# Query fold of layers 1 and 3: standing and moving operands exchanged, results transposed back

### What does this kernel compute?

```python
q_hk  = (hidden_q @ Wq.T).reshape(b, s, 16, 128)
q_big = einsum('bshk,hkq->bshq', q_hk, w_kc_q)        # 192 per head
q_r   = einsum('bshq,hqr->bhsr', q_big, W_qr)         # 64 per head
k_r   = einsum('bld,hdr->bhlr', kv_rope, W_kr)
scores = einsum('bhsr,bhlr->bhsl', q_r, k_r)
ctx_c = einsum('bhsl,bld->bhsd', softmax(scores), kv_rope)
out   = einsum('bhsd,hkd->bshk', ctx_c, w_kc_kv).reshape(b, s, 2048) @ Wo.T
```

### What was edited?

Before, a head's query weights stood in the array (two column halves c of 128 x 128) and G moved over them by 64 columns: 2 matmuls a head. Now G of a head stands (128 x 64), on array columns 0 to 63 for even and 64 to 127 for odd heads, and the head's query weights move over it by 256 columns, read as two runs of 128 with a stride of two elements: 1 matmul a head. The results lie transposed, so ScalarE copies each bank to a new SBUF array `AT`, TensorE transposes that back into the same bank in four 128 x 128 transposes a group (`query_turn`), and ScalarE and VectorE make the high and low parts from it as before; the low part is now one instruction of 512 columns a group, not two of 256. In both layers all four groups of the fold come ahead of the transposes of the choice and all four turns behind them. The diff, whole:

```diff
--- before.py
+++ after.py
@@ -1415,12 +1415,12 @@
     W = NT * E
     EX = E + E // 2 if small else E
     XB = (NT + 1) // 2
-    SOON = 2 if capacity else 0
     links = [0]
     with ExitStack() as ctx:
         sb, ps = arrays_of(nc, ctx, f"ro{layer}")
         wqr, wkr, kckv, wo, kcq, wq = (weights[name] for name in ("wqr", "wkr", "kckv", "wo", "kcq", "wq"))
         F, G = sb("F", [CQ, H, 2, DC]), sb("G", [128, H, DC])
+        AT = sb("AT", [128, 4, 512])
         cwx, cwT = sb("cwx", [128, NT, EX]), sb("cwT", [EX, T])
         cw = cwx[:, :, 0:E]
         gw = sb("gw", [128, 2, E])
@@ -1435,6 +1435,9 @@
         lgv = lg[:, 0:W].rearrange("p (t e) -> p t e", t=NT)
         norm = Norm(K, ctx)
 
+        def own(a, g):
+            return a[:, 2 * g:2 * g + 2].rearrange("p a c z d -> p (a c z d)")
+
         def wide(col):
             return col[:, :, None].to_broadcast([128, NT, E])
 
@@ -1492,11 +1495,20 @@
 
                 def query_fold(g):
 
+
                     pe.wait_ge(kept.sem, kept.at(8 + g + 1))
-                    for h in range(4 * g, 4 * g + 4):
-                        for c in range(2):
-                            at = (h % 4) * 128 + c * DC
-                            last = nc.tensor.matmul(bank[:, g, at:at + DC], wq[:, h, c::2], G[:, h, :], start=True, stop=True)
+                    for i in range(2):
+                        for z in range(2):
+                            h = 4 * g + 2 * i + z
+                            last = nc.tensor.matmul(bank[64 * z:64 * z + 64, g, i * D:(i + 1) * D].rearrange("p (c n) -> p c n", c=2), G[:, h, :],
+                                                    wq[:, h, :].rearrange("p (n c) -> p c n", c=2), start=True, stop=True)
+                    last.then_inc(folded.sem, 1)
+
+                def query_turn(g):
+
+                    pe.wait_ge(kept.sem, kept.at(12 + g + 1))
+                    for i in range(4):
+                        last = nc.tensor.transpose(bank[:, g, i * 128:(i + 1) * 128], AT[:, g, i * 128:(i + 1) * 128], K.ident[:, :])
                     last.then_inc(folded.sem, 1)
 
                 pe.wait_ge(first.sem, first.at(32))
@@ -1532,19 +1544,19 @@
                             last = nc.tensor.matmul(cum[:, t * E:(t + 1) * E], before[:, 1, :], sel[:, o, :],
                                                     start=False, stop=t == NT - 1 and o == t - 1, skip_group_check=True)
                     last.then_inc(counted.sem, 1)
-                for g in range(SOON):
+                for g in range(4):
                     query_fold(g)
                 pe.wait_ge(chosen.sem, chosen.at(1))
                 for t in range(NT):
                     nc.tensor.transpose(ct[0:EX, t // 4, t % 4 * 128:(t % 4 + 1) * 128], cwx[:, t, :], K.ident[:, :]).then_inc(turned.sem, 1)
-                for g in range(SOON, 4):
-                    query_fold(g)
+                for g in range(4):
+                    query_turn(g)
 
             @block.scalar
             def _(act):
                 def query_high(g):
-                    act.wait_ge(folded.sem, folded.at(10 + g + 1))
-                    fold_high(nc, K, g, bank[:, g, :]).then_inc(high.sem, 1)
+                    act.wait_ge(folded.sem, folded.at(14 + g + 1))
+                    nc.scalar.copy(own(K.Ah, g), bank[:, g, :]).then_inc(high.sem, 1)
 
                 norm.scalar(act)
                 for g in range(2):
@@ -1567,12 +1579,13 @@
                 for g in range(4):
                     act.wait_ge(folded.sem, folded.at(6 + g + 1))
                     nc.scalar.copy(K.Bt[:, 2 * g:2 * g + 2, :].rearrange("p h o -> p (h o)"), bank[:, g, :]).then_inc(kept.sem, 1)
-                for g in range(SOON):
-                    query_high(g)
+                for g in range(4):
+                    act.wait_ge(folded.sem, folded.at(10 + g + 1))
+                    nc.scalar.copy(AT[:, g, :], bank[:, g, :]).then_inc(kept.sem, 1)
                 for n, (a, b) in enumerate(((0, 512), (512, T))):
                     act.wait_ge(turned.sem, turned.at(b // 128))
                     nc.scalar.copy(cwT[:, a:b], ct[0:EX, n, 0:b - a]).then_inc(copied.sem, 1)
-                for g in range(SOON, 4):
+                for g in range(4):
                     query_high(g)
 
             @block.vector
@@ -1631,7 +1644,7 @@
                 dve.nop().then_inc(chosen.sem, 1)
                 for g in range(4):
                     dve.wait_ge(high.sem, high.at(g + 1))
-                    fold_low(nc, K, g, bank[:, g, :]).then_inc(low.sem, 1)
+                    nc.vector.tensor_tensor(own(K.Al, g), bank[:, g, :], own(K.Ah, g).bitcast(F32), ALU.subtract).then_inc(low.sem, 1)
         norm.end()
     loaded.base += 48
     scored.base += 1
@@ -1643,7 +1656,7 @@
         counted.base += 2
     first.base += 32
     rest.base += 64
-    for c, n in ((xturned, XB), (xcopied, 2 * XB), (xlow, XB), (folded, 14), (kept, 12), (high, 4), (low, 4), (turned, NT), (copied, 2),
+    for c, n in ((xturned, XB), (xcopied, 2 * XB), (xlow, XB), (folded, 18), (kept, 16), (high, 4), (low, 4), (turned, NT), (copied, 2),
                  (stored, 32 if small else 16)):
         c.base += n
```

### Where does the old version spend its time?

One profiled execution on the slowest core, in us unless ns is written; L12 is line 12 of the kernel. 1 busy time (PEld: TensorE's weight loads), 2 busy tenths in 40 slices (PEclk: granted clock), 3 DMA queues, 4 the chain that ended last, 5 costly groups with the idle time before them and its releaser, 6 DMA issues. The chain is left out here.

```text
span 2555.2 us, 41778 instructions
## 1 busy us (share of the span) xinstructions
PE 2351.5 (92%) x14288; PEld 1618.1 (63%) x14288; DVE 1773.5 (69%) x2936; ACT 962.2 (38%) x1314; POOL 1470.6 (58%) x854
## 2 busy tenths in 40 slices
PE   5979999999899998899999999997878799999995
PEld 5645555555899986555555488995545555555563
DVE  6867777773399997677777426995777567777716
ACT  2213444442333332344444413332311244444425
POOL 2746888885055553388888803551200079898940
PEclk9988999999799998999999978997789899999997
DMA  7543535342444334244344154432100333535300
GB/s 253 193 150 89 122 88 122 88 111 95 142 123 114 108 107 105 62 97 115 96 114 96 31 174 101 118 101 72 50 25 1 85 91 91 120 90 119 80 25 15
DMA packets 113418, 254.16 MB, mean 99 GB/s; under 512 B 45334, under 2 KB 68358, under 8 KB 111968
## 3 DMA queue, kind: packets, MB, share of 16 engines
q1 hardware_dynamic: 113312, 252.76, 37.3%
HBM read 228.36 MB, written 24.35 MB: 99 GB/s over the span
## 5 line engine op out<-in xcount | busy, mean ns | idle before, releaser
L1064 DVE TENSOR_REDUCE at_mx<-at_pm 112x1 f32<-112x500 f32 x1152 | 722.5, 669 | 296.4 <-PE at_pm L876 295.6
L851 POOL TENSOR_TENSOR at_pp<-at_p 125x896 f32<-125x896 f32 x288 | 632.1, 2196 | 177.3 <-ACT at_p L1040 177.1
L1040 ACT ACTIVATE at_p<-at_sc 125x896 f32<-125x896 f32 x576 | 497.8, 916 | 603.0 <-PE at_sc L910 602.8
L921 PE MATMUL at_cx<-at_p,keys_v 125*64 125x448 f32 x2304 | 495.7, 551 | 0.0
L858 POOL TENSOR_TENSOR at_pp<-at_pp 125x896 f32<-125x896 f32 x192 | 405.7, 2113 | 11.5
L876 PE MATMUL at_pm<-keys_kr,at_qr 64*112 64x500 f32 x1152 | 290.1, 452 | 28.4 <-DVE at_mx L1064 19.0
L876 PEld LDWEIGHTS at_pm<-keys_kr,at_qr 64*112 64x112 f32 x1152 | 140.1, 173 | 225.8 <-DVE at_mx L1064 164.0
L921 PEld LDWEIGHTS at_cx<-at_p,keys_v 125*64 125x64 f32 x2304 | 140.2, 136 | 209.1 <-issue 169.5
L1899 POOL TENSOR_TENSOR ex_al<-ex_a,ex_ah 128x896 fp32r<-128x896 f32 x64 | 137.7, 2151 | 219.4 <-ACT ex_ah L1872 219.4
L901 PE MATMUL at_sc<-at_qh,keys_kh 64*125 64x448 f32 x1152 | 219.9, 369 | 0.0
L903 PE MATMUL at_sc<-at_ql,keys_kh 64*125 64x448 f32 x1152 | 216.9, 365 | 0.0
(11 more groups left out here) (309 smaller groups left out, 3773.6 us busy)
## 6 DMA issues: line engine op xcount, KB each, us to landing
keys_kr<-keys_turned_high SPq DMA_DIRECT2D x96, 375.0 KB, 8.8
keys_kh<-keys_turned_high SPq DMA_DIRECT2D x96, 375.0 KB, 5.1
keys_kl<-keys_turned_low SPq DMA_DIRECT2D x96, 375.0 KB, 7.2
keys_v<-keys_roped SPq DMA_DIRECT2D x48, 375.0 KB
ex_cx<-choice SPq DMA_DIRECT2D x32, 336.0 KB, 4.9
ex_cx<-choice SPq DMA_DIRECT2D x32, 224.0 KB, 4.3
ex_cx<-choice SPq DMA_DIRECT2D x16, 448.0 KB, 4.5
w_f<-in_Wg SPq DMA_DIRECT2D x32, 192.0 KB, 2.9
```

Of the source, the lines that this page charges most:

```text
L851: nc.gpsimd.tensor_tensor(pp[:, slot, :, :], p[:, 2 * i % SLOTS, :, :], p[:, (2 * i + 1) % SLOTS, :, :], ALU.add).then_inc(paired.sem, 1)
L921: last = nc.tensor.matmul(cx[64 * z:64 * z + 64, 0, 0:W], v[:, u, c, :], p[:, c % SLOTS, z, :], start=c == 0, stop=c == KC - 1)
L1040: nc.scalar.activation(p[:, c % SLOTS, :, :], sc[0:KP, c % 2, :, 0:W], ACT.Exp).then_inc(exped.sem, 1)
L1064: nc.vector.tensor_reduce(mx3[:, u, at:at + 1], pm[0:PW, m % 2, 0:MW], AX.X, ALU.max).then_inc(maxread.sem, 1)
```

### What were the times without the change?

| | us |
|---|---|
| median of 3 runs | 2563.64 (2559.27 to 2564.14) |
| the profiled execution's own time | 2557.0 |
| its span | 2555.2 |
| TensorE busy | 2351.5 (92%) |
| VectorE busy | 1773.5 (69%) |
| ScalarE busy | 962.2 (38%) |
| GpSimd busy | 1470.6 (58%) |
| mean granted TensorE clock | 0.943 |

### Did it help?

The kernel needs nearly the same time, 0.29% less.

| | before | after |
|---|---|---|
| median, 7 runs each, us | 2562.78 (2555.97 to 2564.14) | 2553.75 (2552.13 to 2556.98) |
| the profiled execution's own time | 2557.0 | 2552.13 |
| its span | 2555.2 | 2550.1 |
| TensorE busy | 2351.5 | 2352.7 |
| mean granted TensorE clock | 0.943 | 0.940 |

The ratio, of the means of the seven runs, is 0.9971, 95% interval 0.9959 to 0.9982: 7.4 us faster (0.0029 x 2562.8), between 4.6 and 10.5. The two medians lie 9.0 us apart, inside that interval.

A forecast was written before the change was run, and what follows sets the result against it. The prediction took the chain of TensorE's folds, ScalarE's copies and VectorE's last subtraction to end each block, ahead of the experts. Savings of 1.3 + 5.0 + 0.7 = 7.0 us gave 2556.8 us, range 2551.0 to 2562.5.

The forecast's parts named there:

- The stage ends on one chain: Folds' block: nothing overlaps TensorE's folds, ScalarE's copies and VectorE's last subtraction; the experts start only behind that chain.
- A pass of the new fold costs 0.105 us: Layer 0's query fold: 32 passes at the output fold's 0.105 us each, about 3.4 us in place of 7.65.
- Layer 0's block 1.3 us less: Layer 0: the last subtraction, after fold, transposes, turns and casts, ends at 689.7 instead of 691.0, 1.3 us less.
- Layer 1's block 5.0 us less: Layer 1: the block, which ended at 1549.0, gets 5.0 us shorter, taken between a rising-clock and a low-clock case.
- the case of 6.3: Layer 1: clock rises after about 3.4 us of the new fold; block ends near 1542.7, 6.3 us less.
- the case of a low clock: Layer 1: clock stays low, fold takes 6.8 us, turning 1.7 and 3.9; end near 1546.5, 2.5 us less.
- A clock already up when the experts open gives 0.7 more: Start of the experts, behind the block: a clock already up there may give 0.7 us more.
- The sum of 7.0: Whole kernel: 1.3 for layer 0, 5.0 for layer 1 and 0.7 at the experts' opening make 7.0 us saved.
- The way to the other side: Both folds: stride-two reads double a pass, costing 3.4 us more in layer 0, up to 6.8 in layer 1; time about 2566.

### Why the time fell by 7.4 us, and what the forecast had right and wrong

**The main cause.** The two blocks of folds, in which TensorE, ScalarE and VectorE form one chain ahead of the experts, became shorter by 1.6 us in layer 0 and by 6.6 us in layer 1, together 8.2. In both it is the form of the query fold that pays: about 5 us of the 8.2 come because the granted clock rises from 0.50 to 1.00 in the course of the new fold in layer 1, where the old one stayed at 0.50, and about 1.6 us in each layer because the new fold with its turns is shorter at the same clock. With the new form in the old order the kernel took 0.9974 of the time before (0.9962 to 0.9987), against 0.9971 with both; with the new order and the old form 1.0011 (0.9998 to 1.0025).

**Why the form is cheaper at the same clock.** The old fold loaded 128 x 128 query weights for every 64 moving columns. Its weight loads ran without a gap: 64 in 7.6 us, 0.119 each at full clock. Layer 0 of the kernel before:

```profile
681.86 7.62 PEld L1499 LDWEIGHTS ro_bank<-ro_G,fold_wq 128*128 128x128 f32 x64
682.00:689.60 7.60, 7.60 (x66) 7.47 (x64) 2.27 (x6) 2.55 (x5) 0.00 (x0) 1.00 0.12 25
```

(The second line is a stretch: its length, busy us of PE, PEld, DVE, ACT and POOL, the granted clock, DMA share, GB/s.) The new fold loads 64 columns and moves 256 of them at 0.11 us a pass, half as many passes. It needs two things. The standing side must be narrow: with the 256 columns cut into twice 128, the same 64 passes as of old took 3.8 us and not 7.65. And neighbouring passes must lie on different column halves: put on one half (which leaves half of the results out), they took 0.22 us each, the fold 7.4 us, and layer 0's block was 2.0 us longer than before the change. The page "TensorEngine Tiling (Array Packing)" of the Trainium skill, section "When to Use Tiling", names this very move for 64 moving columns, "swap + 2× column tiling" in its words; the runs agree, with that factor of two between one half and two. The page "TensorE: Matmul & The Clock Gate" of the Trainium skill, section "LDWEIGHTS (loading the stationary operand)", puts a load at its columns divided by 1.2, in ns, which would be 107 ns for 128 columns; the trace has 119 at full clock and 215 at the low level, and the measurement decides.

In layer 0, where the clock was up in either kernel, the fold saved 3.9 us and gave back 1.9 for the sixteen transposes that turn the results; with 0.1 less between its pieces, TensorE's part became 2.1 us shorter. Then 0.5 went to a longer tail: the last subtraction ended 1.9 us behind the last turn, and 1.4 behind the last pass of the old fold. What remained was 1.6.

**Why layer 1 gained four times as much: the clock.** There the old fold stood behind counting matmuls of 32 moving columns. The granted clock was 1.00 in them and 0.50 from some 0.2 us behind the fold's start to the end of the block, and the fold took 13.8 us (6.88 and 6.93). Layer 1 of the kernel before, the counting, the second half of the fold, and a stretch of each:

```profile
1527.88 4.77 PE L1532 MATMUL ro_cum<-ro_sel,ro_before 128*128 128x32 f32 x42
1540.65 6.93 PE L1499 MATMUL ro_bank<-ro_G,fold_wq 128*128 128x64 f32 x32
1527.90:1532.40 4.50, 4.50 (x43) 4.50 (x41) 0.00 (x0) 0.20 (x1) 0.00 (x0) 1.00 0.00 0
1540.70:1547.60 6.90, 6.88 (x33) 6.69 (x32) 0.83 (x3) 1.18 (x3) 0.00 (x0) 0.50 0.07 17
```

The new form also started at 0.50 but was at 1.00 some 3 us later, and the transposes and turns had the full clock too. That 5.9 us of the old fold's 13.8 were clock is shown by the run in which only layer 1's output fold was moved between the counting and the old query fold: the old fold then ran at 1.00 in 7.9 us. From its start to the experts' first matmul it was 12.2 us there and 18.8 before, so the low clock cost the old form 6.6 us. The same stretch of the new form is 10.6 us in layer 0, at full clock all through, and 12.2 in layer 1, so it cost the new form 1.6. The difference of 5.0 us is the clock's, and the other 1.6, as in layer 0, the form's. Every variant of the new form that was tried brought the clock up in the course of layer 1's fold (moves of 256 or 128 columns, one half or two, four groups in a row or two). Both old-form folds behind the counting left it down, the one with the whole 13.9 us in a row as well, though TensorE was busy all the time. The level fell within 0.3 us of the fold's start in either kernel, in the changed one just ahead of its first pass, so it was not the old form that brought it down (in the changed kernel the mean was 0.67 from 1532.8 to 1533.2 us, and the first pass came at 1533.13). Which property of the new form brings it back, the runs do not separate.

**What the forecast said, point by point.**

- *The stage ends on one chain, so what the fold saves shows up in the time.* Right: in the profiled executions the experts' first matmul came 2.3 us behind the last subtraction in both kernels.
- *A pass of the new fold costs 0.105 us, read off the output fold of the same form.* Right: 0.110 (32 loads in 3.53 us; to the end of the last pass the fold took 3.8).
- *Layer 0's block 1.3 us less.* Right, measured 1.6. ScalarE's casts came at a pace of 0.50 us and not 0.6.
- *Layer 1's block 5.0 us less, between 6.3 with a risen clock and 2.5 with a low one.* The mechanism was right, the size was off: the clock rose as it had in the output fold, which has the same form, and the case of 6.3 measured 6.6. The 5.0 held back 1.3 us for the case of a low clock, which did not come.
- *A clock already up when the experts open gives 0.7 more.* This step failed. The experts opened at 0.50 in the changed kernel in both layers, as they had before, and the low stretch at their start was about 4.7 us in layer 0 (3.2 before) and 4.6 in layer 1 (5.0 before). Two stretches of it in the changed kernel:

```profile
691.90:696.30 4.40, 4.40 (x12) 3.92 (x13) 0.00 (x0) 0.67 (x1) 1.81 (x2) 0.50 1.03 257
1545.40:1549.60 4.20, 4.20 (x12) 3.72 (x13) 0.00 (x0) 0.64 (x1) 1.78 (x2) 0.50 1.02 254
```

  At half speed that costs (1.5 - 0.4) / 2, about 0.6 us, instead of giving 0.7. Both kernels leave TensorE idle at the barrier, 3.7 us before and 4.2 after, since the turns end earlier than the casts and subtractions behind them. With the new form in the old order the experts did open at 1.00 in both layers, but the clock fell to 0.50 about 1.2 us later, for some 3 us.
- *The sum of 7.0.* That it met the measured 7.4 so closely is luck, because the misses cancel: 1.6 + 6.6 - 0.6 = 7.6. Taken from the median of 2563.64 the sum gives 2556.6 and not the 2556.8 that was written down; the measured median is 2553.75, about 3 us below either and inside the range.
- *The way to the other side: the moving weights are read with a stride of two elements, and that doubles a pass.* It did not: 0.110 us a pass with the stride, 0.105 to 0.111 in the output fold, which reads its columns in a row.

### What carries over to other kernels?

Where a float32 matmul moves few columns over a wide standing operand, count the loads' time: if the weight loads run without a gap, exchange the operands, put neighbours on different column halves, and pay for the turn back with transposes only if they cost less than the loads saved (here 1.9 against 3.9 us). Look at the granted clock of the very stretch before pricing it, since the same fold took 7.9 or 13.8 us depending on what stood ahead of it. Keep a store that ends a block out from behind long work: with it last, a change of order alone cost 1.9 us.

### What did the runs show of the hardware that was not expected?

- The old fold held the low clock level for 13.9 us in a row with TensorE busy without a gap (granted clock 0.50, 64 passes with 128-column loads and 64 moving columns), yet it ran at 1.00 for all of its 7.7 us where it found the clock up. The fold did not bring the level back by itself, and did not lose it either. The latent fold, of 64 moving columns over 128-column loads too, also ran at 0.50 for 13.7 us in a row ahead of it in layer 0.
- The turns kept the full level: sixteen transposes in 1.91 us, 0.119 each at 1.00, the pace of a 128-column load. The page "TensorE: Matmul & The Clock Gate" of the Trainium skill, section "Part 4: PE-mode transpose", says that the full clock does not engage for transpose mode. Here they ran at it behind matmuls; whether transposes alone would raise it no run here shows.
- Code that the change does not touch moves by some 3 us with the clock level it happens to get. Layer 0's router logits, the same 28 passes, took 6.02 us in the profiled execution before and 3.21 after. In layer 1 it was the other way round, 3.30 before and 6.02 after. Layer 0:

```profile
656.20 6.02 PE L1518 MATMUL ro_lg<-ro_gw,x_normed_turned 128*128 128x32 f32 x28
```

```profile
659.24 3.21 PE L1530 MATMUL ro_lg<-ro_gw,x_normed_turned 128*128 128x32 f32 x28
```

  The first line is of the kernel before, the second of the changed one. An effect of 0.3% is therefore read from stretches around the change, and the whole from several runs.
